# A two-layer graph network on one core: gathers ahead of stores in layer 1, indices and deviations earlier in the search

**Profiler page.** One profiled execution on the slowest core, in us unless ns is written; L12 is line 12 of the kernel. 1 busy time (PEld: TensorE's weight loads), 2 busy tenths in 40 slices (PEclk: granted clock), 3 DMA queues, 4 the chain that ended last, 5 costly groups with the idle time before them and its releaser, 6 DMA issues. The chain is left out here.

```text
span 900.3 us, 8413 instructions
## 1 busy us (share of the span) xinstructions
PE 602.6 (67%) x2112; PEld 330.6 (37%) x2112; DVE 595.3 (66%) x1615; ACT 287.7 (32%) x622; POOL 566.1 (63%) x556
## 2 busy tenths in 40 slices
PE   3987774768641355799488898962375686629783
PEld 3554442434321353555155555421122232214231
DVE  4589999799996665899489999760370533522421
ACT  4576555446620011334134454440110111110110
POOL 7888760042077777777777775145457777777772
PEclk9999996889985587999699999995786988968887
DMA  9999999979987948787888886036444667755662
GB/s 306 293 349 345 347 346 390 385 245 363 358 311 215 190 134 293 210 233 230 248 245 269 252 243 206 36 118 223 139 118 118 198 210 242 233 173 178 181 183 89
DMA packets 103959, 212.64 MB, mean 236 GB/s; under 512 B 26098, under 2 KB 27887, under 8 KB 103906
## 3 DMA queue, kind: packets, MB, share of 16 engines
q0 software_dynamic: 37760, 106.96, 41.0%
q1 hardware_dynamic: 59474, 96.39, 32.1%
q10 hardware_dynamic: 6672, 8.69, 2.8%
HBM read 187.25 MB, written 31.58 MB: 243 GB/s over the span
## 5 line engine op out<-in xcount | busy, mean ns | idle before, releaser
L1061 POOL DMA_INDIRECT arena<-table,idx_all x188 | 187.9, 1000 | 58.3 <-issue 55.8
L1452 PE MATMUL bank<-arena 128*128 128x512 f32 x312 | 163.1, 685 | 90.4 <-DMA arena<-table,idx_all 69.9
L1107 POOL DMA_INDIRECT arena<-table,idx_all x156 | 157.0, 1006 | 47.6 <-issue 46.1
L1534 DVE FIND_INDEX8 arena<-ones,arena 128x8 uint32<-128x520 f32 x256 | 177.5, 694 | 0.0
L1335 PE MATMUL bank<-arena 128*128 128x512 f32 x256 | 131.2, 660 | 37.3 <-ACT arena L1144 37.3
L1452 PEld LDWEIGHTS bank<-arena 128*128 128x128 f32 x312 | 66.8, 220 | 186.7 <-issue 152.9
L1376 PE MATMUL bank<-ident,arena 128*128 128x128 f32 x752 | 94.1, 285 | 52.1 <-DVE arena L1656 52.1
L1017 POOL DMA_INDIRECT pair_adj<-in_adj_dram,pair_idx x80 | 102.0, 1275 | 25.7 <-issue 24.5
L1376 PEld LDWEIGHTS bank<-ident,arena 128*128 128x128 f32 x752 | 88.1, 148 | 72.4 <-DVE arena L1656 67.1
L1841 DVE TENSOR_TENSOR bank<-bank,x_all 128x512 f32<-128x512 f32 x32 | 22.3, 696 | 129.9 <-PE bank L1452 129.8
L1656 DVE TENSOR_TENSOR arena<-arena,bank 128x2048 f32<-128x2048 f32 (+8 forms) x32 | 105.2, 3287 | 1.1
(11 more groups left out here) (223 smaller groups left out, 799.1 us busy)
## 6 DMA issues: line engine op xcount, KB each, us to landing
arena<-in_adj_dram SPq DMA_DIRECT2D x31, 2048.0 KB, 16.1
table<-arena ACTq DMA_DIRECT2D x32, 265.0 KB
x_all<-in_x_dram SPq DMA_DIRECT2D x32, 256.0 KB, 12.6
arena<-table,idx_all POOLq DMA_INDIRECT x344, 3.9
table<-arena SPq DMA_DIRECT2D x16, 256.0 KB, 4.1
x_dram<-x_all SPq DMA_DIRECT2D x12, 256.0 KB, 4.1
x_all<-x_dram SPq DMA_DIRECT2D x12, 256.0 KB, 3.7
arena<-in_adj_dram SPq DMA_DIRECT2D x2, 1024.0 KB, 7.0
```

The costliest lines, as they stand in the source:

```text
L1061: g.indirect_dma_start(ring[:, at + k, :], None, table0, bass.IndirectOffsetOnAxis(ap=idx_all[:, s, column:column + 1], axis=0), bounds_ch ...
L1107: g.indirect_dma_start(ring[:, RING1[j] + k, 0:D], None, table1, bass.IndirectOffsetOnAxis(ap=idx_all[:, t, k:k + 1], axis=0), bounds_chec ...
L1452: last = mm(bank[j % 4][:], edge_diag[j % 2][:, k, :], ring[:, RING1[j] + k, 0:D], start=(k == 0), stop=(k == caps(t) - 1))
L1534: found_at = v.max_index(found[u][:, g, :], ones8[:], adj_sb[b][:, g, :])
```

**Old kernel.**

| | before |
|---|---|
| time, median of 3 | 904.6 us (899.86 to 905.01) |
| profiled execution | 902.04 us, span 900.3 us |
| PE / DVE / ACT / POOL busy | 602.6 / 595.3 / 287.7 / 566.1 us |
| layer 1's gathers (L1107) | 156, 157.0 us busy |
| layer 1's stores (L1113) | 32, 32.8 us busy, 32.1 us idle before them |

**Task.**

```python
h = relu(layernorm(x))
Wh = einsum('nf,hfd->hnd', h, W)                          # 8 heads of 64
e = leaky_relu(e_src[:, :, None] + e_dst[:, None, :], 0.2)
att = softmax(where(adj[None] > 0, e, NEG))
out = mlp(elu(att @ Wh))                                  # 512-256-128-256-512
x = x + out
h = relu(layernorm(x))
scores[:, sub, obj] = (q[sub] * k[obj]).sum(-1) / 8       # 0 for other neighbours
scores[:, diag] = 1e-7
attn = softmax(where(adj > 0, scores, -inf))
x = x + (attn.sum(0) / 8) @ h
```

**Modification.** Four edits. GpSimd issues the gathers of layer 1's tiles 0 to 7 before the first store, then up to two stores per tile until it is three tiles behind again. The fetches of x from HBM come behind one more load of scores in the sync queue. The first half's records are read, and its indices made, after tile 25 of the search, and no longer after 26 and 27. The inversion of a deviation moves from the last gap of a tile's search to the first.

```diff
@@ sync @@
-                if t == 26:
+                if t == 25:
                     load_records(0)
@@
             for n in range(QUADS):
                 load_scores(n)
-                while fetched < AWAY and SEQ.index(fetched + XS) < n * QUAD + 1:
+                while fetched < AWAY and SEQ.index(fetched + XS) < n * QUAD - 3:
                     fetch_x2(fetched)
                     fetched += 1
@@ gpsimd @@
+            put_out = 0
             for s in range(TILES):
                 gather_late(s)
                 if s == 2:
...
-                if s >= 3:
-                    scatter_out(s - 3)
-            for s in range(TILES - 3, TILES):
+                if s >= 7:
+                    for _ in range(2):
+                        if put_out <= s - 3:
+                            scatter_out(put_out)
+                            put_out += 1
+            for s in range(put_out, TILES):
                 scatter_out(s)
@@ vector, front(t) @@
-                    if t >= 3 and g == SEG - 1 and t + 3 < TILES:
+                    if t >= 3 and g == 0 and t + 3 < TILES:
                         spread(t + 3)
@@ vector @@
-                if t == 27:
+                if t == 25:
                     indices(0)
```

**Effect.** Change in run time: -0.38%.

The changed kernel takes 899.33 us (median of 20 runs, 897.06 to 904.04), the kernel before 903.39 us (20 runs, 899.86 to 906.75). The ratio is 0.9962, 95% interval 0.9952 to 0.9973: about 4 us faster, where 13.5 us were forecast. The profiled execution took 897.06 us, its span is 895.3 us.

What follows compares the result with a forecast made beforehand. GpSimd's queue of indirect transfers was taken to bound layer 1. From 904.6 us, 12 us net in layer 1 and 1.5 us in the front were subtracted, giving about 891 us, 8 in 10 between 884 and 898.

Steps and rivals of the forecast that it cites:

- the sum: Whole kernel: 904.6 less 12 us in layer 1 and 1.5 us in the front, about 891 us.
- what comes back in layer 1: Layer 1: late output 3, late weights of tile 5 and early stores 5 and 7 cost an estimated 4 us.
- the front: Everything up to layer 0's first gather: 1 to 2 us won, entered in the sum as 1.5.
- What bounds layer 1: Layer 1: GpSimd's queue of indirect transfers bounds it, 156 gathers of 1006 ns; both waits vanish, 15.7 us.
- this very chain: Layer 1: output 3 waits for store 0, tile 5's weights and 15 matmuls start late, stores 5 and 7 wait; 4 us.
- The indices two tiles earlier: Adjacency search: indices 14 us earlier, fetches of x well before 246.07 us, gathers at about 264 us, 2 to 3 us won.
- The inversion in the first gap: Adjacency search: the deviation is late at tile 18, where VectorE's wait grows from 5.42 to about 12 us.
- The search was to end: Adjacency search: ends about 6 us later, mostly off GpSimd's path.
- The forecast's case for a loss: Search and projection: VectorE waits at most tiles, they end some 20 us later, about 913 us; slower by over 1% 0.04.
- Their place behind the loads of scores: Layer 1: moving the fetches of x frees VectorE, which isn't the bound there; counted as nothing.

**Why the prediction was wrong.**

**The main cause.** Two terms of the sum failed: what comes back in layer 1 was put at 4 us and was 8.4, and the front (everything up to the first gather of layer 0) was to win 1.5 us and cost about 2. The larger miss is layer 1's. The change set layer 1's first store behind the gathers of tile 7, and there are three output buffers. Output 3 therefore waited 14.52 us for store 0, and VectorE, which takes its work in order, made tile 5's weights behind it, at 685.85 us. GpSimd got rid of waits of 13.80 and 1.86 us, and got new ones of 5.16 and 3.25 us ahead of stores 5 and 7: 7.25 us remained of 15.66. With eight output buffers and the same order VectorE's wait and both new ones vanished, and the kernel took 891.01 us where the changed one takes 899.33. With three buffers and the first store behind tile 5's gathers it took 892.10 us.

**What bounds layer 1: right.** The forecast held that the queue of gathers bounds it and that a wait taken from GpSimd is time won. With eight buffers all of it was: 15.9 us from the first fetch of layer 1 to the end.

**What comes back: right in kind, half in size.** The forecast named this very chain, output 3 behind store 0, tile 5's weights and 15 matmuls behind that, stores 5 and 7 too early. It put 4 us on it; the trace has 8.41, since the matmuls of tile 5 began no sooner than before (68.15 us behind the first fetch of layer 1, before 68.10). This term was the larger miss: 12 us forecast for layer 1, 7.1 measured.

**The indices two tiles earlier: put too high.** They were to win 2 to 3 us, by an estimate that the table's last rows would be there at 264 us. The fetches of x did begin sooner, at 239.72 us where it was 246.07, but the gathers behind them waited 8.45 us for those rows and began at 268.78 us. In all seven kernels that ran the first gather comes 14.8 to 15.6 us behind VectorE's last inversion of a deviation (its reciprocal, for layernorm), wherever the fetches of x stand; before, these fetches happened to end at nearly the same moment, which looked like the bound and was one of two. With the early indices and the inversion back in its old place the first gather came 0.7 to 1.6 us sooner than in the two kernels with the old front, counted from tile 5's inversion, which no edit moves: less than the 2 to 3 us, and from three single traces.

**The inversion in the first gap: right at tile 18, wrong on the path.** A wait of about 12 us was forecast in the search of tile 18, and it was 12.52; it delays the search and not the projection, which keeps its distance of 79.6 to 79.7 us from there to the last inversion in all seven kernels. What was missed is the switch at tile 3: two inversions with one segment between them, and a wait of 4.82 us that delays the search behind it. The search does reach the projection, through the count of neighbours behind tile 17, for which TensorE stood still 17.45 us and, with the inversion back, 12.51 us; it went on 112.1 us behind tile 5's inversion, and 108.2 us with the inversion back. From tile 5's inversion to the one in tile 18's search it is 121.7 to 122.7 us with the inversion in the last gap, 125.2 to 126.0 us in the first. With the inversion alone put back the kernel took 895.66 us, 3.7 us under the change, and its first gather came 3.8 us sooner behind tile 5's inversion. With all of the front's edits undone it took 897.48 us, 1.9 us under the change; there the intervals of the medians overlap, but the traces agree with a cost of 2 to 3 us. The search was to end about 6 us later; its last segment begins 9.8 us later (282.40 where it was 272.58). The forecast's case for a loss, VectorE waiting for deviations at most tiles, didn't come: behind the first 50 us it waits at tiles 3 and 18 only.

**The fetches of x: right.** Their place behind the loads of scores was counted as nothing; with them put back ahead of these loads the kernel took 899.17 us.

**The sum.** Layer 1 gave 7.1 us where 12 were forecast, the front took about 2 us where it was to give 1.5. That leaves about 5 us in the spans and 4.1 in the medians.

**What to carry to other kernels.**

An order that lets one queue run ahead of its stores has to be checked against the buffers that these stores set free: here a lead of eight tiles over stores with three output buffers turned 13.80 us of GpSimd's waiting into 14.52 us of VectorE's, in front of the next big tile's weights, and two tiles less of a lead took 7.2 us off the time. Before moving work off a queue because it ends last, look for the second one that ends at the same moment. And when a step is moved within a period, cost the one period in which it comes early, since a wait there shifts what follows, and look for the place where another engine waits for it: here it was a count that TensorE wants behind tile 17.

**What the runs showed of the hardware.**

An indirect store holds its buffer longer than its record in GpSimd's timeline tells. Store 0 stands there from 681.66 us for 1.00 us, and VectorE is released at 684.51 us, 2.85 us after the start. The Trainium skill says so in "Perfetto Trace Analysis", section "DMA Instruction — SWDGE (GPSIMD)": the profiler's end is where the descriptors have been generated, not where the data have moved. The trace agrees as far as it can: the record ends at 682.66 us, and the buffer is free 1.85 us later.

Four traces of kernels with the same front (the changed one, and those with eight output buffers, with the first store behind tile 5's gathers and with the fetches of x put back) have tile 5's inversion of a deviation at 48.63, 49.33, 51.73 and 52.87 us. Over 4 us of spread thus arise in the first 50 us, as much as the whole result, and are carried on: each stage behind that point, up to the first fetch of layer 1, agrees within 1 us among them. Intervals from a point behind the start tell such kernels apart in single traces, and spans don't.
